# One 128-column stationary tile per batch in place of two 64-column tiles, in the score products of an attention layer

## The chip, the cores and the metric

The kernel runs on one core of one Trainium2 chip. The metric is the device time of one execution, in microseconds (us); the median of three runs is the number that a change is judged by.

## The reference, cut to what matters

The kernel computes one decoder block over 32 batches of 64 rows of width 256: a causal cross-attention, then a self-attention, then a quantised MLP. Only the scores of the self-attention are touched. It has 16 query heads of width 128 that share 4 key heads, four query heads to each:

```python
B, N, D = (2, 256, 256)      # of the parameters; here x is (32, 64, 256)
H, HKV, HD = (16, 4, 128)
...
q = q * cq + rotate_half(q) * cq
k = k * ck + rotate_half(k) * ck
k = jnp.repeat(k, G, axis=1)
v = jnp.repeat(v, G, axis=1)
scores = jnp.einsum('bhnd,bhmd->bhnm', q, k) * scale
attn = jax.nn.softmax(scores, axis=-1)
out = jnp.einsum('bhnm,bhmd->bhnd', attn, v)
```

For one batch and one head the scores are a 64x64 product over a head width of 128.

## The kernel before, in words

All instructions are written out by hand for each engine, and semaphores order them; no planner is involved. The work falls into three phases. Phase 1 is the cross-attention (0 to about 118 us of the profile), phase 2 the self-attention (118 to about 416 us), phase 3 the MLP, whose first parts are spread into phase 2 and whose rest runs after it. The 32 batches are worked on in four chunks (`CHUNKS`) of eight (`CB`), that is 512 rows. Within a chunk phase 2 loops over eight pairs of heads (`PAIRS`), so there are 32 turns of its loop in all.

In one turn TensorE does the following, in this order (function `phase_2` of TensorE, from L1558): `weight_v` (L1456, its products on L1465: probabilities times values, for a pair finished earlier, in row tiles of 64 rows); then the scores of the present pair (L1573 to L1578); then `project_o` and `project_q`, which go through the helper `three_passes` (L1217 to L1219: a product with both operands split into a high and a low part, three matmuls with 512 moving columns each); then four transposes of the probabilities of the present pair (helper `transpose`, L392), for which it waits on `p2_p`; and whatever else the turn has late in it. In the first turn of all there is a projection of phase 1 (`project`, L1305) right behind the scores, and the first two turns have no `weight_v`.

The scores of a pair go into one PSUM bank, number 3: 128 partitions, of which the upper 64 belong to one head of the pair (`e` = 0) and the lower 64 to the other (`e` = 1), times eight batches of 64 keys. The stationary operand of each product is the queries `qT_sb` (head width on the partitions), the moving one the keys `kT`; both are plain fp32, and each such product is executed as two pairs of a weight load (LDWEIGHTS) and a MATMUL. So a turn has 8 batches x 2 heads x 2 = 32 loads and 32 matmuls.

The queries get into `qT_sb` by VectorE, in `evacuate_q` (L916): it multiplies a PSUM bank of 128x512 by the cosines and writes the half of `qT_sb` that belongs to that head of the pair, through the view `qT2`. When the scores are there, VectorE takes their maximum (L1134), subtracts it (L1136), ScalarE makes the exponential (L802), and VectorE sums (L1147), inverts (L1149) and scales (L1151); the end of L1151 is `p2_p`. ScalarE then copies the transposed probabilities out of PSUM (L816). VectorE also writes the low half of the attention output (`o_low`, L1014) into a layout with several strides.

Two parts of phase 1 use the same kinds of tiles and are read beside the scores: `attend` (L1283) has 128x64 stationary column tiles in pairs as well, with 34 moving columns, and `first_q` at the kernel's start uses `three_passes` with 256 moving columns. `turn_rounded` (L389) transposes 16-bit data.

Of the kernel before, what the change touches and what calls it, by code (L numbers as in the profile page):

```python
# [38 lines left out]
BATCH, SQ, D = 32, 64, 256  # L39
# [6 lines left out]
CB = CR // SQ  # L46
# [31 lines left out]
def build(nc, x, ctxT, x_wqT, x_wkT, x_wvT, x_woutT, a_wq, a_wk, a_wv, a_wo, f_norm, f_wgvT, f_woutT,  # L78
          c_ident, c_causal, c_cosq, c_cosk, out):
    es = ExitStack()  # L80
    with es:
        def sb(name, shape, dt=F32):
            return es.enter_context(nc.sbuf_tensor(name, shape, dt))
# [36 lines left out]
        qT_sb = sb("qT_sb", [P, 1024])  # L120
# [26 lines left out]
        with ExitStack() as p2:  # L147
            def sb2(name, shape, dt=F32):
                return p2.enter_context(nc.sbuf_tensor(name, shape, dt))
            kT = sb2("kT", [P, AG, CR])  # L150
# [18 lines left out]
        psum = es.enter_context(nc.psum_tensor("psum", [P, 8, 512], F32))  # L169
# [117 lines left out]


        qT1 = qT_sb[:, :].rearrange("p (m r) -> p m r", m=KD)
        qT2 = qT_sb[:, :].rearrange("p (e b q) -> p e b q", e=2, b=CB)  # L290
        xwq_raw = pT_sb[:, 0, 0:KD * D].rearrange("p (k n) -> p k n", k=KD)
        s2_sb = sc_sb[:, 0, CR:2 * CR]
        yT_sb = sc_sb[:, 1, :].rearrange("p (c r) -> p c r", c=KD)
# [26 lines left out]
        def attended(c, i, first):  # L320

            if i < 2:
                return [] if first else [(c - 1, AG - 1, i % 2)]
            return [(c, i // 2 - 1, i % 2)]
# [6 lines left out]
        def projected(c, i, first):  # L331

            if i < 4 and first:
                return [], []
            b, g = (c - 1, AG - 2 + i // 2) if i < 4 else (c, i // 2 - 2)
            h = GH * g + 2 * (i % 2)
            return ([(b, h), (b, h + 1)], []) if i == 3 else ([(b, h)], [(b, h + 1)])
# [53 lines left out]
        def transpose(dst, src, idn):  # L391
            return nc.tensor.matmul(dst, src, idn, start=True, stop=True, is_transpose=True)  # L392
# [821 lines left out]
        def _(pe):  # L1214
# [85 lines left out]
            def project(c, o):  # L1300
                pe.wait_ge(p1_oe, c * CT + o + 1)
                if c == 0 and o == 0:
                    pe.wait_ge(s_wout, 16 * KD)
                for k in range(KD):
                    last = nc.tensor.matmul(psum[:, 7, 0:D], xoT[:, k, :], xwout[:, k, :],  # L1305
                                            start=k == 0, stop=k == KD - 1)
                last.then_inc(p1_y, 1)
# [16 lines left out]
            def v_front_2(c, j):  # L1324
                pe.wait_ge(p2_qe, c * AH + j + 3)
                rs = slice(j * P, (j + 1) * P)
                for k in range(KD):
                    last = three_passes(bank(j % 2), hT_hi[:, k, rs], hT_lo[:, k, rs],
                                        wkv_hi[:, 1, k, :], wkv_lo[:, 1, k, :], k)
                last.then_inc(p2_v, 1)  # L1330
# [125 lines left out]
            def weight_v(c, g, s):  # L1456
                pe.wait_ge(p2_pe, c * PAIRS + 2 * g + 2)
                if g == 0:
                    pe.wait_ge(p2_ve, c * CT + 2 * s + 2)
                if s >= 1 or g >= 1:  # L1460
                    pe.wait_ge(p2_ol, (c * AG + g) * CT + 2 * s)
                for t in (2 * s, 2 * s + 1):
                    for e in range(2):
                        rows = slice(e * SQ, (e + 1) * SQ)
                        last = nc.tensor.matmul(psum[:, 4 + e, (t % 2) * 2 * P:(t % 2 + 1) * 2 * P],  # L1465
                                                v_sb[rows, t, g * AD:(g + 1) * AD], pT2[rows, g % 2, t, :],
                                                start=True, stop=True, skip_group_check=True)
                last.then_inc(p2_o, 1)

            def project_o(c, h):  # L1470
                g = h // GH
                pe.wait_ge(p2_ol, (c * AG + g) * CT + CT)
                for m in range(KD):
                    ms = slice(m * P, (m + 1) * P)
                    last = three_passes(bank(6 + m), wo_hi[:, h, ms], wo_lo[:, h, ms],
                                        oT_hi[:, g % 2, h % GH, :], oT_lo[:, g % 2, h % GH, :], h, AH)
                if h == AH - 1:
                    last.then_inc(p2_y, 1)
# [82 lines left out]
            def phase_2(c, first, more):  # L1561


                for i in range(PAIRS):
                    n = c * PAIRS + i
                    early, late = projected(c, i, first)
                    if first and i == 4:
                        pe.wait_ge(s_pieceused, N_ATT)

                    for b, g, s in attended(c, i, first):  # L1570
                        weight_v(b, g, s)
                    pe.wait_ge(p2_qe, c * AH + 2 * i + 2)
                    for b in range(CB):  # L1573
                        for e in range(2):
                            last = nc.tensor.matmul(  # L1575
                                psum[e * SQ:(e + 1) * SQ, 3, b * SQ:(b + 1) * SQ],
                                qT2[:, e, b, :], kT[:, i // 2, b * SQ:(b + 1) * SQ], start=True, stop=True,
                                skip_group_check=True)  # L1578
                    last.then_inc(p2_s, 1)
                    if first and i == 0:  # L1580
                        project(CHUNKS - 1, CT - 1)
                    if i == 4 and not first:
                        pe.wait_ge(p2_x, c * CT)
                    for b, h in early:
                        project_o(b, h)
                    if i == 0 and c >= 2:
                        turn_unit(2 * c - 4)
                    if i == 2 and c >= 2:
                        turn_unit(2 * c - 3)
                    if i == PAIRS - 1 and more:  # L1590
                        k_front_2(c + 1, 0)
                    elif i < PAIRS - 1:
                        project_q(c, 2 * i + 2)
                    turned = first and i == 3
                    if first and i == 3:
                        k_front_2(c, 3)
                    if i == PAIRS - 1 and more:
                        k_front_2(c + 1, 1)
                    elif i < PAIRS - 1 and not turned:
                        project_q(c, 2 * i + 3)  # L1600
                    if first and i == 2:
                        k_front_2(c, 2)
                    if i < 2 and first:
                        v_front_2(c, 2 * i)
                    if i == 0 and first:
                        v_front_2(c, 1)
                    if i == PAIRS - 1 and not more:
                        for b, h in late:
                            project_o(b, h)
                        gate_value(0, 0)  # L1610
                    pe.wait_ge(p2_p, n + 1)
                    if not (first and i == 0):
                        pe.wait_ge(p2_pe, n)
                    if i == 0 and c >= 2:
                        pe.wait_ge(p3_qe, 2 * c - 3)
                    if i == 2 and c >= 2:
                        pe.wait_ge(p3_qe, 2 * c - 2)
                    for j in range(CT):
                        last = transpose(psum[:, 2, j * P:(j + 1) * P],
                                         s2_sb[:, j * P:(j + 1) * P],  # L1620
                                         ident[:, :])
                    last.then_inc(p2_pT, 1)
                    if turned:
                        project_q(c, 2 * i + 3)
                    if i == 3 and not first:
                        transpose_y(c - 1)
                    if i < 2 and not first:
                        v_front_2(c, 2 * i)
                    if i < 2 and not (first and i == 0):
                        v_front_2(c, 2 * i + 1)  # L1630
                    if i == PAIRS - 1 and more:
                        k_front_2(c + 1, 2)
                        k_front_2(c + 1, 3)
                        project_q(c + 1, 0)
                        project_q(c + 1, 1)
                    if i < PAIRS - 1 or more:
                        for b, h in late:
                            project_o(b, h)
                    if i == PAIRS - 2 and more:
                        pe.wait_ge(p2_qe, c * AH + AH)  # L1640
                        transpose_rows(c + 1, 0, p2_hn, p2_hT)
# [68 lines left out]
```

## Time and profile before

| | |
|---|---|
| median of three runs | 499.29 us (498.83 to 499.52) |
| the profiled execution, its own time | 500.36 us |
| its span in the trace | 498.6 us |
| TensorE busy | 477.9 us, 96% of the span |
| granted TensorE clock, mean over the span | 0.997 |
| VectorE busy | 357.0 us, 72% |
| ScalarE, GpSimd busy | 218.0 us (44%), 197.6 us (40%) |

The 1.8 us between the span and the profiled execution's own time lie around the instructions of the program. In the rows below, PE is TensorE's matmul side and PEld its weight loads, which are recorded apart; DVE is VectorE, ACT ScalarE, POOL GpSimd. Matmuls are pipelined, so the durations of neighbouring ones overlap, and what one costs in a stream is read from start to start.

### The profile page before, as it was taken

To read this page: it belongs to the slowest core of one execution; us is meant where nothing else is said; L and a number is where in the kernel's file an instruction comes from. 1 tells how busy PE (TensorE), PEld (TensorE's weight loads), DVE (VectorE), ACT (ScalarE), POOL (GpSimd) and SP (SyncE) were. 2 spreads that over 40 slices of the span, in tenths; PEclk is the share of its full clock that TensorE was granted. 3 is DMA by queue.
4 is the path that set the end of the run, shared out by engine and by line. 5 is a ranking of instruction groups with operands and counts; after the bars stand their busy time and mean duration, and the time that the engine had idled before them with its cause. 6 is when DMAs were issued, how large, how long until landed. Compare 5 with 4: busy or idle time off the path is not lost.

```text
span 498.6 us, 10127 instructions
## 1 busy us (share of the span) xinstructions
PE 477.9 (96%) x4160; PEld 359.6 (72%) x4160; DVE 357.0 (72%) x760; ACT 218.0 (44%) x336; POOL 197.6 (40%) x190
## 2 busy tenths in 40 slices
PE   8699999999989999999999999999999999988996
PEld 3476767777767887777787778778777776654554
DVE  4877787775687974468885646987556876769995
ACT  4666565643553222233332333231333224356896
POOL 4333445260000699998324000140300052317896
PEclk9999999999999999999999999999999999998999
DMA  4725243420330011111000000000000000000112
GB/s 117 213 36 142 62 104 70 127 83 1 128 105 3 21 44 43 42 43 33 1 2 0 2 1 0 1 1 1 0 1 2 1 1 0 1 0 24 42 36 72
DMA packets 21341, 20.08 MB, mean 40 GB/s; under 512 B 9136, under 2 KB 17200, under 8 KB 21296
## 3 DMA queue, kind: packets, MB, share of 16 engines
q1 hardware_dynamic: 20832, 18.98, 13.7%
q8 instruction: 33, 0.54, 0.4%
q10 hardware_dynamic: 464, 0.46, 0.3%
q14 instruction: 12, 0.10, 0.1%
HBM read 15.76 MB, written 2.10 MB: 36 GB/s over the span
## 4 chain that ended last, share of the span: by engine, by line
PE 84%; DVE 9%; issue 2%; ACT 2%; POOL 1%; DMA 1%; ACTq 0%; POOLq 0%; DVEq 0%
PE psum L1217 17%; PE psum L1219 15%; PE psum L1218 15%; PE psum L392 8%; PE psum L1465 7%; PE psum L1575 7%; PE psum L1509 4%; PE psum L1305 3%; PE psum L1283 3%; PE psum L1373 2%; DVE hid L1073 2%; ACT pT_sb L646 1%; PE psum L1541 1%; PE psum L389 1%; DVE rowf L1078 1%
## 5 line engine op out<-in xcount | busy, mean ns | idle before, releaser
L1134 DVE TENSOR_REDUCE small<-psum 128x8 f32<-128x512 f32 x32 | 22.1, 690 | 65.2 <-PE psum L1575 65.1
L711 ACT CAST oT_hi<-psum 128x512 fp32r<-128x512 f32 x64 | 34.4, 589 | 67.8 <-PE psum L1465 67.6
L486 POOL TENSOR_TENSOR rstd<-veps,power 128x4 f32<-128x4 f32 (+1 forms) x11 | 13.8, 1253 | 115.7 <-DVE mv L864 115.7
L1217 PE MATMUL psum<-oT_hi,wo_hi 128*128 128x512 f32 x128 | 55.7, 435 | 0.0
L1217 PE MATMUL psum<-hT_hi,wq_hi 128*128 128x512 f32 x128 | 51.3, 400 | 0.1
L1219 PE MATMUL psum<-oT_lo,wo_hi 128*128 128x512 f32 x128 | 50.9, 397 | 0.0
L916 DVE TENSOR_TENSOR qT_sb<-psum,cosq 128x512 f32<-128x512 f32 x64 | 43.8, 684 | 9.7 <-PE psum L1219 9.5
L1218 PE MATMUL psum<-oT_hi,wo_lo 128*128 128x512 f32 x128 | 50.6, 396 | 0.0
L816 ACT COPY pT_sb<-psum 128x512 f32<-128x512 f32 x32 | 18.8, 588 | 72.2 <-PE psum L392 72.2
L1219 PE MATMUL psum<-hT_lo,wq_hi 128*128 128x512 f32 x128 | 50.1, 391 | 0.0
L1218 PE MATMUL psum<-hT_hi,wq_lo 128*128 128x512 f32 x128 | 50.0, 391 | 0.0
L1014 DVE TENSOR_TENSOR oT_lo<-psum,oT_hi 128x512 fp32r<-128x512 f32 x64 | 43.2, 680 | 5.6 <-ACT oT_hi L711 5.6
L802 ACT ACTIVATE sc_sb<-sc_sb 128x512 f32<-128x512 f32 x32 | 20.2, 633 | 49.0 <-DVE sc_sb L1136 49.0
L392 PE MATMUL psum<-ident,sc_sb 128*128 128x128 f32 x288 | 39.6, 273 | 1.3 <-DVE sc_sb L1151 1.0
L1575 PEld LDWEIGHTS psum<-kT,qT_sb 128*64 128x64 f32 x1024 | 32.4, 138 | 10.9 <-issue 9.8
L392 PEld LDWEIGHTS psum<-ident,sc_sb 128*128 128x128 f32 x288 | 33.7, 140 | 6.8 <-DVE sc_sb L1151 1.9
L1575 PE MATMUL psum<-kT,qT_sb 128*64 128x64 f32 x1024 | 36.9, 225 | 0.6 <-DVE qT_sb L916 0.6
L1465 PE MATMUL psum<-pT_sb,v_sb 64*128 64x256 f32 x256 | 36.3, 402 | 0.5 <-DVE oT_lo L1014 0.5
L1509 PE MATMUL psum<-wgv,uT_sb 128*128 128x512 bf16 x128 | 31.4, 386 | 5.2 <-DVE hid L1073 5.2
L552 POOL TENSOR_TENSOR sc_sb<-sc_sb,norm_w 128x256 f32<-128x256 f32 x16 | 12.2, 769 | 59.1 <-DVE sc_sb L1050 59.1
L528 POOL TENSOR_SCALAR stage<-stage,winv 128x512 f32<-128x512 f32 x12 | 24.1, 2012 | 18.7 <-DVE winv L1029 18.7
L542 POOL TENSOR_SCALAR hidr<-hid,rowf 128x512 f32<-128x512 f32 x31 | 21.1, 692 | 25.3 <-DVE rowf L1087 19.2
(154 smaller groups left out, 1073.8 us busy)
## 6 DMA issues: line engine op xcount, KB each, us to landing
stage<-a_wq SPq DMA_DIRECT2D x8, 256.0 KB, 3.5
stage<-a_wo SPq DMA_DIRECT2D x8, 256.0 KB, 3.3
wgv<-f_wgvT SPq DMA_DIRECT2D x4, 512.0 KB, 3.8
stage<-f_wgvT SPq DMA_DIRECT2D x8, 256.0 KB, 2.6
out<-xres SPq DMA_DIRECT2D x16, 128.0 KB, 1.7
xres<-x SPq DMA_DIRECT2D x3, 512.0 KB, 4.6
kbd<-kraw SPq DMA_DIRECT2D x48, 32.0 KB, 2.1
wdown<-f_woutT SPq DMA_DIRECT2D x4, 256.0 KB, 4.2
```

The costliest lines, as they stand in the source:

```text
L392: return nc.tensor.matmul(dst, src, idn, start=True, stop=True, is_transpose=True)
L528: nc.gpsimd.tensor_scalar(st, st, winv[:, which:which + 1], 1.0, ALU.mult, ALU.min).then_inc(s_pq, 1)
L711: nc.scalar.copy(o_rows(oT_hi, g, s, e), bank(4 + e).rearrange("p (t h q) -> p t h q", t=2, h=GH)).then_inc(p2_oh, 1)
L916: nc.vector.tensor_tensor(qT2[:, h % 2, :, :], bank(h % 2).rearrange("p (b k) -> p b k", b=CB), per_batch(cosq), ALU.mult).then_inc(p2_qe, 1)
L1014: nc.vector.tensor_tensor(o_rows(oT_lo, g, s, e), bank(4 + e).rearrange("p (t h q) -> p t h q", t=2, h=GH), f32(o_rows(oT_hi, g, s, e)), A ...
L1134: nc.vector.tensor_reduce(small[:, 4, 0:CB], ps, AX.X, ALU.max).then_inc(p2_mx, 1)
L1217: nc.tensor.matmul(dst, w_hi, m_hi, start=k == 0, stop=False)
L1218: nc.tensor.matmul(dst, w_lo, m_hi, start=False, stop=False)
L1219: return nc.tensor.matmul(dst, w_hi, m_lo, start=False, stop=k == nk - 1)
L1465: last = nc.tensor.matmul(psum[:, 4 + e, (t % 2) * 2 * P:(t % 2 + 1) * 2 * P], v_sb[rows, t, g * AD:(g + 1) * AD], pT2[rows, g % 2, t, :], ...
L1509: last = nc.tensor.matmul(bank(b), uT_sb[:, t % SLOTS, k * P:(k + 1) * P], wgv[:, k, c0:c0 + HALF], start=k == 0, stop=k == KD - 1)
L1575: last = nc.tensor.matmul(psum[e * SQ:(e + 1) * SQ, 3, b * SQ:(b + 1) * SQ], qT2[:, e, b, :], kT[:, i // 2, b * SQ:(b + 1) * SQ], start=Tr ...
```

## The change

The queries of a pair are laid out in `qT_sb` batch by batch, the two heads of a batch side by side (64 columns each), in place of one head's eight batches and then the other's. The scores of one batch are then one product with a 128-column stationary tile that fills all 128 partitions of the bank's 64 columns, in place of two products with 64 columns each. VectorE's write on L916 goes through the new `qT2` and so steps over the other head's 64 columns between batches.

```diff
-        qT2 = qT_sb[:, :].rearrange("p (e b q) -> p e b q", e=2, b=CB)
+        qT2 = qT_sb[:, :].rearrange("p (b e q) -> p e b q", e=2, b=CB)
+        qT_pair = qT_sb[:, :].rearrange("p (b n) -> p b n", b=CB)
...
                     for b in range(CB):
-                        for e in range(2):
-                            last = nc.tensor.matmul(
-                                psum[e * SQ:(e + 1) * SQ, 3, b * SQ:(b + 1) * SQ],
-                                qT2[:, e, b, :], kT[:, i // 2, b * SQ:(b + 1) * SQ], start=True, stop=True,
-                                skip_group_check=True)
+                        last = nc.tensor.matmul(psum[:, 3, b * SQ:(b + 1) * SQ], qT_pair[:, b, :],
+                                                kT[:, i // 2, b * SQ:(b + 1) * SQ], start=True, stop=True)
                     last.then_inc(p2_s, 1)
```

## Rows read from the trace of the kernel before

**Rows 1.** The page: busy time by engine, and the chain by engine.
```profile
PE 477.9 (96%) x4160; PEld 359.6 (72%) x4160; DVE 357.0 (72%) x760; ACT 218.0 (44%) x336; POOL 197.6 (40%) x190
...
PE 84%; DVE 9%; issue 2%; ACT 2%; POOL 1%; DMA 1%; ACTq 0%; POOLq 0%; DVEq 0%
```

**Rows 2.** Stretch; length; busy us (count) of PE, PEld, DVE, ACT, POOL; PEclk, DMA.
```profile
117.80:415.70 297.90, 296.33 (x2333) 234.71 (x2333) 207.69 (x433) 98.00 (x172) 101.33 (x73) 1.00 0.06 20
200.95:212.04 11.09, 11.09 (x82) 8.78 (x80) 5.35 (x9) 3.47 (x6) 10.76 (x7) 1.00 0.16 47
```

**Rows 3.** TensorE's longest wait in phase 2: total us, times, longest.
```profile
PE psum L392 <- DVE sc_sb L1151: 1.0, 1, 1.0
```

**Rows 4.** The scores' line: counts and durations (ns), and who waited for it.
```profile
L1575 PEld LDWEIGHTS psum<-kT,qT_sb x1024: 132/138/139, 117.9 to 415.5; 128*64 128x64 f32 x171
...
  DVE small L1134: 65.1, 27
```

**Rows 5.** The chain by time (start, us, what): one turn, the last.
```profile
201.02 1.08 PE psum L1575 x32
202.10 0.42 PE psum L1217
202.53 0.23 PE psum L1218
...
414.65 1.08 PE psum L1575 x32
```

**Rows 6.** Timeline of weight loads, start and us, around the scores of one turn.
```profile
200.95 0.14 PEld L1575 LDWEIGHTS psum<-kT,qT_sb 128*64 128x64 f32 x2 [0.33 <-issue]
...
200.95 0.20 PEld L1575 LDWEIGHTS psum<-kT,qT_sb 128*64 128x64 f32 x4 [0.33 <-issue]
...
200.95 1.01 PEld L1575 LDWEIGHTS psum<-kT,qT_sb 128*64 128x64 f32 x32 [0.33 <-issue]
202.03 0.19 PEld L1217 LDWEIGHTS psum<-oT_hi,wo_hi 128*128 128x128 f32 x1
202.14 0.19 PEld L1218 LDWEIGHTS psum<-oT_hi,wo_lo 128*128 128x128 f32 x1
```

**Rows 7.** Timeline of weight loads of the cross-attention's `attend`.
```profile
36.02 1.01 PEld L1283 LDWEIGHTS psum<-vbd,pT_sb 128*64 128x64 f32 x32 [0.37 <-issue]
```

**Rows 8.** The chain again: a run of twelve fp32 transposes.
```profile
227.27 1.31 PE psum L392 x12
```

**Rows 9.** Timeline of weight loads at the start, 256 moving columns: first and fourth.
```profile
11.49 0.19 PEld L1219 LDWEIGHTS psum<-hT_lo,xwq_hi 128*128 128x128 f32 x1
...
11.85 0.19 PEld L1219 LDWEIGHTS psum<-hT_lo,xwq_hi 128*128 128x128 f32 x1
```

**Rows 10.** Timeline of the matmuls behind the same scores.
```profile
202.36 0.40 PE L1218 MATMUL psum<-oT_hi,wo_lo 128*128 128x512 f32 x1
```

**Rows 11.** Timeline of one turn: scores read, probabilities done, transposes begun.
```profile
202.15 0.69 DVE L1134 TENSOR_REDUCE small<-psum 128x8 f32<-128x512 f32 x1 [5.53 <-PE psum L1575]
...
205.22 0.69 DVE L1151 TENSOR_TENSOR sc_sb<-sc_sb,small 128x512 f32<-128x512 f32 x1
...
206.05 0.14 PEld L392 LDWEIGHTS psum<-ident,sc_sb 128*128 128x128 f32 x1
```

**Rows 12.** Timeline of an earlier turn, where the load waits for the probabilities.
```profile
138.76 0.69 DVE L1151 TENSOR_TENSOR sc_sb<-sc_sb,small 128x512 f32<-128x512 f32 x1
...
139.50 0.37 PEld L392 LDWEIGHTS psum<-ident,sc_sb 128*128 128x128 f32 x2
139.73 0.27 PE L392 MATMUL psum<-ident,sc_sb 128*128 128x128 f32 x1
```

**Rows 13.** Two lines of VectorE: counts and durations (ns).
```profile
L916 DVE TENSOR_TENSOR qT_sb<-psum,cosq x64: 678/682/694, 113.6 to 412.3; 128x512 f32<-128x512 f32 x64
...
L1014 DVE TENSOR_TENSOR oT_lo<-psum,oT_hi x64: 678/680/692, 139.4 to 428.3; 128x512 fp32r<-128x512 f32 x64
```

**Rows 14.** The chain again: eight 16-bit transposes.
```profile
439.01 0.46 PE psum L389 x8
```

## The prediction

> **What bounds the kernel now.** I read the page first. TensorE is busy for 96% of the span and carries 84% of the chain that ended last, VectorE 9% [rows 1]. Then the stretches: in phase 2, from 117.8 to 415.7 us, where all instructions of the change lie, TensorE's matmuls fill 296.33 of 297.90 us at a granted clock of 1.00, which is the 2.4 GHz level, and VectorE fills 207.69. In one turn of the loop, 11.09 us long, TensorE is busy throughout and VectorE for 5.35 us [rows 2]. TensorE's longest wait for another engine in all of phase 2 is 1.0 us, once [rows 3]. VectorE, the other way round, waits 65.1 us for the scores, in 27 turns [rows 4]. So a microsecond that is added to TensorE's work in a turn, or taken from it, moves the end by that microsecond, 32 times over, until the work of VectorE or ScalarE becomes the later one.
>
> The scores take 1,024 weight loads, 32 in every turn, each with its matmul [rows 4]. In the chain they stand as 1.08 us a turn, in the turn at 201 us as in the last one, and the product right behind them takes 0.42 us where the next takes 0.23 [rows 5].
>
> **What sets the pace of the scores.** The first two loads of a turn, one for each column tile, end 0.14 us after they began; the first four have ended after 0.20 us. So a tile's second load begins about 0.06 us behind its first. All 32 have ended after 1.01 us: a tile takes a load and a matmul every (1.01 - 0.14) / 15 = 0.058 us, and its neighbour does the same beside it [rows 6]. `attend` has the same 64-column loads but 34 moving columns in place of 64, and its 32 loads take 1.01 us too [rows 7]. So the moving columns don't set this pace, the loads do. The forecast stands on this row: a tile takes 0.058 us for 64 fp32 columns, and the moving columns are hidden beside the next load.
>
> **What a 128-column fp32 load costs.** Where two of them meet with nothing in between, the second begins 0.11 us behind the first, at 202.14 after 202.03 [rows 6]. That is about twice the gap of the 64-column loads, and nothing loads beside them, since this tile is the whole array. Twice the pace of a 64-column tile would be 0.116 us. I take 0.112 us for a load with 64 moving columns hidden beside it, nearer the gap of 0.11, which is that of the same load. No row has this very shape, so I bound it. From below: twelve fp32 transposes with a 128x128 tile each come every 1.31 / 12 = 0.109 us [rows 8]. From above: the products with 256 moving columns at the kernel's start have loads of the same kind at 11.49 and, three later, at 11.85, one every 0.120 us, and have four times the columns to hide [rows 9].
>
> **The change part by part.**
>
> *The scores themselves.* Before: from the first load of the block, at 200.95 [rows 6], to the second product behind it, at 202.36 [rows 10], are 1.41 us. They are made of 0.93 us of loads at the pace of 0.058, 0.15 us in which the column tiles run empty before the first whole-array load at 202.03, 0.11 for that load, and 0.23 for the first product (the last 0.01 is rounding). After: sixteen loads of 128 columns, and then L1217's own, which is of the same kind and can hide behind no more than 64 moving columns. From the first to the second 0.11; then 15 x 0.112 = 1.68; 0.11 for L1217's load; 0.23 for its product, the distance of such products in the chain [rows 5]. That is 2.13 us. The emptying between column tiles and whole array is in the 1.41 and not in the 2.13, so it is accounted for; that between `weight_v` and the scores stays. Difference: +0.72 less the 0.01 of rounding, +0.71 us a turn, x 32 = +22.7 us. The same with the lower bound of 0.109: +0.67 and +21 us; with the upper of 0.120: +0.83 and +27 us. The first two turns have no `weight_v` ahead of the scores; I count them alike, and either could be off by 0.2 us.
>
> The Trainium skill has a rule that speaks against this change (TensorE: Matmul & The Clock Gate, LDWEIGHTS): a weight load takes the number of stationary columns divided by 1.2, in ns, so 107 ns for 128 columns, whatever the number of rows. With that for all seventeen loads the estimate for a turn is +0.64 us, and 519.8 us in all; the pace in rows 6 lies a little above this rule, and I keep to the rows.
>
> *The softmax behind the scores.* The last score product begins at 200.95 + 0.93 = 201.88, VectorE at 202.15; its probabilities are ready at 205.22 + 0.69 = 205.91, and the transposes' load begins at 206.05 [rows 11]. In an earlier turn that load does have to wait; it begins 0.05 us after the probabilities (138.76 + 0.69 to 139.50) and the transpose at 139.73 [rows 12], 0.23 behind, as if nothing had been late. So the margin is 0.14 - 0.05 = 0.09 us. With the emptying gone, TensorE's next work stands 0.15 us closer behind the last score, so the load comes about 0.06 us late. But a load needs 0.11 us and has a product of 0.23 to hide behind: 0.12 to spare. I take nothing for this; at most it is 0.06 x 32 = 2 us.
>
> *VectorE's write of the queries.* L916 will write runs of 64 numbers with gaps, in place of 512 in a row. L1014 writes a layout with several strides in 680 ns, L916 its plain one in 682 [rows 13]. So nothing; the cover is VectorE's 5 us free in a turn [rows 2], and without it the cost would be 64 times whatever the write gained in length.
>
> *Removed and unchanged.* Of L1575, 512 loads and 512 matmuls go. No DMA, wait or semaphore moves. Phases 1 and 3 run as before. A longer turn makes nobody else late: the other engines wait longer.
>
> Sum: +22.7 us. Against the profiled execution's own 500.36 us this is 523.1. That execution lies 1.07 us above the median of the runs; from the median, 499.29 + 22.7 = 522.0 us.
>
> **The rivals.**
>
> *Faster: the whole array is loaded as quickly as its two halves are now.* At present 128 columns get into the array every 0.058 us, through two tiles at once [rows 6]. If a whole-array load could use both ways, a turn would take 16 x 0.058 + 0.11 + 0.23 = 1.27 us against 1.41: -0.14 x 32 = -4.6 us, 494.7 us. For it: a 128-column load need not be long, as 16-bit transposes come every 0.46 / 8 = 0.058 us [rows 14]. Against it: fp32 loads of 128 columns last 0.19 us and follow each other by 0.11, those of 64 columns last 0.14 and follow by 0.06 [rows 4, 6]. It decides if a load's pace is below (1.41 - 0.34) / 16 = 0.067 us. The Trainium skill (TensorEngine Tiling (Array Packing), Restrictions) says that column tiling switches Fast Weight Load off, so this change might bring it back; but its page TensorE: Matmul & The Clock Gate (Weight-path perf modes) grants it only to data that are not FP32, and by that the rival falls away. I give it 0.07.
>
> *Slower still: load and product take turns.* If a whole-array load could not run beside the product before it, a load and its product would take up to 0.11 + 0.058 = 0.168 us, a turn 16 x 0.168 + 0.34 = 3.03, and 32 turns +52 us: 551 us. Against it: 256 moving columns and a load fit into 0.120 us at the kernel's start, which leaves no room for 0.11 of load in sequence [rows 9]. 0.04.
>
> *No difference.* TensorE's loss would have to be hidden, or the tile be split again into what it was. Nothing in rows 2 and 3 could hide it, and the new line names one 128-column tile. 0.01.
>
> **How the numbers follow.** The forecast has 0.88, at 522.0 us; its own range is +21 to +27 + 2, 520.3 to 528.3. The range that I state, 519 to 528, takes in the two bounds of the load and a microsecond below them for the two odd turns and the scatter of the runs; it leaves out the rivals. About 0.2% is what a measurement of this kernel can tell from no change, and all cases but the third rival lie beyond it: faster 0.07, within 0.2% 0.01, slower 0.92.
>
> **What the profile of the changed kernel would show.** L1575 with 512 loads of the form 128*128, each some 190 ns, and 512 matmuls; 16 of them as 1.8 to 1.9 us in the chain; loads 0.11 us apart inside the block; L1217's first load right behind the last score product and not 0.15 us later; L1134's wait for the scores longer by some 0.6 us a turn; L916 still at 0.68 us; phase 2 longer by 22 to 23 us, phases 1 and 3 as long as now. I am wrong if the loads come less than 0.07 or more than 0.13 us apart, or if TensorE's wait for L1151 grows past a few us in all: then the softmax chain, not the loads, sets part of the loss.

## The result, and the profile after

The changed kernel takes 523.84 us (median of four runs, 523.03 to 524.24) against 499.40 for the kernel before in the same comparison: a ratio of 1.0483, 95% interval 1.0467 to 1.0499. It is slower by some 24 us, and the forecast of 522.0 us with its range of 519 to 528 holds. The profiled execution took 523.03 us, with a span of 521.2.

The page of the changed kernel, busy time by engine and two of the costliest groups. (The change adds one line high up in the kernel, so L1217 to L1219 are now L1218 to L1220, L392 is L393, L910 is L911, L916 is L917, L1014 is L1015 and L1151 is L1152; the scores keep L1575.)

```profile
PE 501.1 (96%) x3648; PEld 383.8 (74%) x3648; DVE 357.0 (68%) x760; ACT 217.9 (42%) x336; POOL 199.0 (38%) x190
...
L1135 DVE TENSOR_REDUCE small<-psum 128x8 f32<-128x512 f32 x32 | 22.1, 692 | 88.2 <-PE psum L1575 88.2
L1575 PEld LDWEIGHTS psum<-kT,qT_sb 128*128 128x128 f32 x512 | 59.6, 191 | 10.7 <-issue 9.6
```

512 instructions fewer on each side of TensorE, VectorE's busy time the same to 0.1 us, and VectorE's wait for the scores up from the 65.1 us of [rows 4] to 88.2. The loads of L1575 now last 191 ns. That is the forecast's outline. The block itself, by the timeline of loads in one turn, in three windows (the first three loads, the first alone, the last fourteen with what follows), and VectorE's first look at the scores, the maximum:

```profile
195.52 0.41 PEld L1575 LDWEIGHTS psum<-kT,qT_sb 128*128 128x128 f32 x3 [0.33 <-issue]
...
195.52 0.19 PEld L1575 LDWEIGHTS psum<-kT,qT_sb 128*128 128x128 f32 x1 [0.33 <-issue]
...
195.74 1.64 PEld L1575 LDWEIGHTS psum<-kT,qT_sb 128*128 128x128 f32 x14
197.30 0.19 PEld L1218 LDWEIGHTS psum<-oT_hi,wo_hi 128*128 128x128 f32 x1
197.41 0.19 PEld L1219 LDWEIGHTS psum<-oT_hi,wo_lo 128*128 128x128 f32 x1
197.65 0.19 PEld L1220 LDWEIGHTS psum<-oT_lo,wo_hi 128*128 128x128 f32 x1
...
197.56 0.69 DVE L1135 TENSOR_REDUCE small<-psum 128x8 f32<-128x512 f32 x1 [3.70 <-PE psum L1575]
```

One load is over after 0.19 us and three after 0.41: 0.11 us each. Sixteen loads lie between 195.52 and 197.30, (197.30 - 195.52) / 16 = 0.111 us, where 0.112 was assumed, and L1218's load follows at that pace with no gap for an emptying of the array. From the first load to the second product behind the block, which begins at 197.65 with L1220's load, are 2.13 us, the 2.13 of the sum, against 1.41 before [rows 6, 10]. Counted over the trace, this distance is 2.11 to 2.13 in all 32 turns, and the difference 0.705 in all of them but the second, where it is 0.56: 22.4 us in all.

VectorE begins its maximum 2.04 us after the first load (197.56), and began 1.20 us after it before (202.15 after 200.95) [rows 6, 11]. That is 0.84 us later, while L1218's load comes only 0.70 us later (1.78 after 1.08). So TensorE's next work stands 0.14 us closer behind the scores; 0.15 was assumed.

The chain of two turns, the next one beginning at 207.48:

```profile
195.59 1.93 PE psum L1575 x16
197.52 0.28 PE psum L1218
197.81 0.24 PE psum L1219
...
207.48 1.94 PE psum L1575 x16
```

The same turn of the kernel before:

```profile
189.93 1.08 PE psum L1575 x32
191.01 0.43 PE psum L1217
```

That turn takes 207.48 - 195.59 = 11.89 us, and took 201.02 - 189.93 = 11.09 [rows 5]. This is 0.80 more, not 0.71. Most turns are longer by 0.68 to 0.72 us; eight are longer by 0.75 to 0.80, and one by 1.16. In these nine TensorE waits for something that VectorE makes behind the scores. The timeline of this turn:

```profile
200.63 0.69 DVE L1152 TENSOR_TENSOR sc_sb<-sc_sb,small 128x512 f32<-128x512 f32 x1
...
201.24 0.68 DVE L917 TENSOR_TENSOR qT_sb<-psum,cosq 128x512 f32<-128x512 f32 x1
201.32 0.40 PE L1220 MATMUL psum<-hT_lo,wq_hi 128*128 128x512 f32 x1
201.38 0.54 PEld L393 LDWEIGHTS psum<-ident,sc_sb 128*128 128x128 f32 x4
201.56 0.60 PE L393 MATMUL psum<-ident,sc_sb 128*128 128x128 f32 x4
201.84 0.68 DVE L1015 TENSOR_TENSOR oT_lo<-psum,oT_hi 128x512 fp32r<-128x512 f32 x1
201.98 0.19 PEld L1218 LDWEIGHTS psum<-wkv_hi,hT_hi 128*128 128x128 f32 x1
```

The transposes' load (L393, 201.38) begins 0.06 us behind the product ahead of it, as the prediction worked out, and loses nothing: the transpose still comes 0.24 us behind that product. But the load behind the transposes, of the next projection of values (the moving operand is named first, so `wkv_hi,hT_hi` is `v_front_2`), waits on the semaphore `p2_qe` until VectorE has written the queries (201.24 + 0.68 = 201.92) and begins 0.06 us after that. In the kernel before the corresponding rows are:

```profile
194.74 0.68 DVE L916 TENSOR_TENSOR qT_sb<-psum,cosq 128x512 f32<-128x512 f32 x1
...
195.51 0.19 PEld L1217 LDWEIGHTS psum<-wkv_hi,hT_hi 128*128 128x128 f32 x1
```

There the queries were ready at 195.42 and the load came at 195.51, at TensorE's own time, with 0.09 - 0.05 = 0.04 us to spare. This second reader of VectorE's chain was not in the prediction. It stands behind the transposes in four of the nine turns. In three others, the last of a chunk, it is a projection of keys that waits on `p2_ke` for VectorE's write of the keys ahead of it:

```profile
186.65 0.68 DVE L911 TENSOR_TENSOR kT<-psum,cosk 128x512 f32<-128x512 f32 x1
...
187.39 0.19 PEld L1218 LDWEIGHTS psum<-hT_hi,wkv_hi 128*128 128x128 f32 x1
```

The remaining two are the third and the fourth turn of all, in which TensorE waited for VectorE's chain before the change too: the next turn's `weight_v` for the low half of the output (L1014, 0.5 us in both kernels), and the transposes for the probabilities, 1.0 us before [rows 3] and 1.1 after.

From the first score load (117.9) to the last block's (437.1) the trace has 319.1 us where the kernel before has 296.7: 22.4 more over 31 turns, of which 31 x 0.705 = 21.9 are the blocks. The rest, 0.5 us, is the eight turns with 0.6 in all and the one of 1.16, in which VectorE's L1152 took 1.07 us in place of 0.69 (why is open; the kernel before has one such instruction too, at 224.64, and there it cost nothing), less some 0.3 by which the first two turns, without `weight_v`, grew less than the others, and 0.01 to 0.02 in each of many turns. The last block adds its own 0.7: 23.1 us in phase 2.

### The profile page after: what moved, and what is told of

It is laid out like the page before. It is cut to its first block, busy times and chain, and to the rows that moved or that the text cites. A ratio compares the mean times of both kernels' runs of the same rounds, so it can differ in the third digit from the quotient of the medians.

```text
span 521.2 us, 9103 instructions
## 1 busy us (share of the span) xinstructions
PE 501.1 (96%) x3648; PEld 383.8 (74%) x3648; DVE 357.0 (68%) x760; ACT 217.9 (42%) x336; POOL 199.0 (38%) x190
## 4 chain that ended last, share of the span: by engine, by line
PE 79%; DVE 9%; SPq 3%; ACT 2%; issue 2%; POOL 2%; DMA 2%; ACTq 0%; DVEq 0%; POOLq 0%
PE psum L1218 15%; PE psum L1220 14%; PE psum L1219 14%; PE psum L1575 12%; PE psum L1466 7%; PE psum L393 6%; PE psum L1510 3%; PE psum L1284 2%; PE psum L1306 2%; SPq L428 2%; DVE hid L1074 2%; PE psum L1374 1%; DVE rowf L1079 1%; DMA xres<-x 1%; PE psum L1542 1%
## 5 line engine op out<-in xcount | busy, mean ns | idle before, releaser
L1135 DVE TENSOR_REDUCE small<-psum 128x8 f32<-128x512 f32 x32 | 22.1, 692 | 88.2 <-PE psum L1575 88.2
L1575 PEld LDWEIGHTS psum<-kT,qT_sb 128*128 128x128 f32 x512 | 59.6, 191 | 10.7 <-issue 9.6
L1575 PE MATMUL psum<-kT,qT_sb 128*128 128x64 f32 x512 | 63.8, 278 | 0.6 <-DVE qT_sb L917 0.6
L1218 PE MATMUL psum<-oT_hi,wo_hi 128*128 128x512 f32 x128 | 55.1, 430 | 0.0
L1218 PE MATMUL psum<-hT_hi,wq_hi 128*128 128x512 f32 x128 | 51.2, 400 | 0.0
L1220 PE MATMUL psum<-oT_lo,wo_hi 128*128 128x512 f32 x128 | 50.7, 396 | 0.0
L1219 PE MATMUL psum<-oT_hi,wo_lo 128*128 128x512 f32 x128 | 50.6, 395 | 0.0
L917 DVE TENSOR_TENSOR qT_sb<-psum,cosq 128x512 f32<-128x512 f32 x64 | 43.8, 685 | 9.1 <-PE psum L1220 8.8
L1220 PE MATMUL psum<-hT_lo,wq_hi 128*128 128x512 f32 x128 | 50.0, 391 | 0.0
L1219 PE MATMUL psum<-hT_hi,wq_lo 128*128 128x512 f32 x128 | 50.0, 391 | 0.0
L1015 DVE TENSOR_TENSOR oT_lo<-psum,oT_hi 128x512 fp32r<-128x512 f32 x64 | 43.3, 681 | 5.6 <-ACT oT_hi L712 5.6
L393 PE MATMUL psum<-ident,sc_sb 128*128 128x128 f32 x288 | 39.6, 273 | 1.5 <-DVE sc_sb L1152 1.1
L393 PEld LDWEIGHTS psum<-ident,sc_sb 128*128 128x128 f32 x288 | 33.7, 140 | 7.4 <-DVE sc_sb L1152 2.6
L1466 PEld LDWEIGHTS psum<-pT_sb,v_sb 64*128 64x128 f32 x256 | 22.1, 186 | 12.3 <-issue 10.5
```

The lines of the kernel that those rows point to most:

```text
L917: nc.vector.tensor_tensor(qT2[:, h % 2, :, :], bank(h % 2).rearrange("p (b k) -> p b k", b=CB), per_batch(cosq), ALU.mult).then_inc(p2_qe, 1)
L1015: nc.vector.tensor_tensor(o_rows(oT_lo, g, s, e), bank(4 + e).rearrange("p (t h q) -> p t h q", t=2, h=GH), f32(o_rows(oT_hi, g, s, e)), A ...
L1135: nc.vector.tensor_reduce(small[:, 4, 0:CB], ps, AX.X, ALU.max).then_inc(p2_mx, 1)
L1218: nc.tensor.matmul(dst, w_hi, m_hi, start=k == 0, stop=False)
L1219: nc.tensor.matmul(dst, w_lo, m_hi, start=False, stop=False)
L1220: return nc.tensor.matmul(dst, w_hi, m_lo, start=False, stop=k == nk - 1)
```

## The experiments

**The layout alone.** New `qT2`, the loop of the kernel before:

```diff
-        qT2 = qT_sb[:, :].rearrange("p (e b q) -> p e b q", e=2, b=CB)
+        qT2 = qT_sb[:, :].rearrange("p (b e q) -> p e b q", e=2, b=CB)
```

> The queries in the new layout (both heads of a batch side by side), but the scores still as two 64-column tiles per batch. Theory (all of the loss is in the weight loads of the wide tile): VectorE's write costs the same, L916 at 0.68 us, and the time is that of the kernel before, 499.4 us within 0.2%. Rival (the strided write, or the softmax chain behind it, has a part in the loss): L916 above 0.70 us and the time 0.5% or more above the kernel before, 502 us or more.

Measured: 499.99 us against 499.64, ratio 1.0007, interval 0.9995 to 1.0019. VectorE's line:

```profile
L916 DVE TENSOR_TENSOR qT_sb<-psum,cosq x64: 679/683/692, 113.2 to 411.9; 128x512 f32<-128x512 f32 x64
```

683 ns against 682 [rows 13]. The layout has no part in the loss.

**The changed kernel again.** No edit.

> The changed kernel once more, in more rounds, for the size of the loss. The block of scores is 0.705 us longer in each of the 32 turns, which is 22.6 us; some turns lose a further 0.08 us. Theory (loads, and a small part from TensorE's waits for VectorE): a ratio of 1.046 to 1.049, 522.5 to 524 us. Rival (a further loss that the profile does not show, as the medians differ by 24.4 us and the spans by 22.6): 1.050 or more.

Measured: 524.29 us against 499.64, ratio 1.0498 (1.0482 to 1.0514). This lies between the 1.049 of the theory and the 1.050 of the rival, and the interval holds both, so the medians do not decide. The blocks take the same 2.11 to 2.13 us. The profile spans 521.9 us and that of the run above 497.3; the 24.6 between them is all in the profile, as 1.2 us ahead of the first score load (118.6 after 117.4), 22.6 from there to the last block's first load, and 0.8 behind it, of which 0.7 is that block.

**Twice the moving columns** (the edit is shown shortened).

```diff
-  matmul(psum[:, 3, b * SQ:(b + 1) * SQ], qT_pair[:, b, :], kT[:, i // 2, b * SQ:(b + 1) * SQ])
+  w = b // 2 * 2
+  matmul(psum[:, 3, w * SQ:(w + 2) * SQ], qT_pair[:, b, :], kT[:, i // 2, w * SQ:(w + 2) * SQ])
```

> The wide tile, with 128 moving columns (the keys of two batches) in place of 64 in each product; each product overwrites part of its neighbour's scores, so the scores of half the batches are those of the wrong queries. Theory (the load sets the pace, the product hides beside it): loads still 0.111 to 0.116 us apart, block under 1.9 us, 523 to 526 us in all. Rival (the product's columns set the pace, or load and product take turns): the products have 0.053 us more each, the loads come 0.16 us apart, and 16 x 32 of them add 27 us: 551 us.

Measured: 525.60 us, ratio 1.0524 (1.0507 to 1.0540). The timeline of loads:

```profile
196.29 1.86 PEld L1576 LDWEIGHTS psum<-kT,qT_sb 128*128 128x128 f32 x16 [0.33 <-issue]
198.07 0.19 PEld L1218 LDWEIGHTS psum<-oT_hi,wo_hi 128*128 128x128 f32 x1
```

Again 198.07 - 196.29 = 1.78 us for sixteen loads. 128 moving columns are hidden as fully as 64, and the total is 1.3 us above that of the changed kernel, not 27. The rival in which load and product take turns is out, and with it any price for moving columns up to 128.

**Half of the batches wide.** Batches 0 to 3 in two tiles each, 4 to 7 as in the changed kernel:

```diff
+                        if b >= CB // 2:
+                            last = nc.tensor.matmul(psum[:, 3, b * SQ:(b + 1) * SQ], qT_pair[:, b, :],
+                                                    kT[:, i // 2, b * SQ:(b + 1) * SQ], start=True, stop=True)
+                            continue
                         for e in range(2):
```

> Four batches of a turn in column tiles, then four with the wide tile; new layout of the queries. Theory (each wide load costs its own time): from the first load to the second product behind the block 0.47 for the tiles, 0.15 for their emptying, 0.11 + 7 x 0.111 for the wide loads, 0.11 + 0.23 for what follows, 1.84 us against 1.41, so +0.43 x 32 = 14 us, 513 us. Rival (a fixed price of the change of tile, one per block, rather than one per load): as much as with eight wide batches, 523 us, or as little as none, 499 us.

Measured: 515.91 us, ratio 1.0322 (1.0303 to 1.0341).

```profile
194.66 0.55 PEld L1580 LDWEIGHTS psum<-kT,qT_sb 128*64 128x64 f32 x16 [0.33 <-issue]
195.28 0.97 PEld L1576 LDWEIGHTS psum<-kT,qT_sb 128*128 128x128 f32 x8
196.16 0.19 PEld L1218 LDWEIGHTS psum<-oT_hi,wo_hi 128*128 128x128 f32 x1
```

The tiles take 195.28 - 194.66 = 0.62 us with the emptying, the wide loads 196.16 - 195.28 = 0.88, or 0.11 each. To the second product behind are 1.85 us, 1.84 expected: the loss goes by the load. The time is 16 us above the kernel before, where the blocks make 14 and 513 us was expected; again some 2 us more than the blocks alone.

**16-bit operands, wide tile and column tiles.** In both, `qT_sb` and `kT` are written and read through a bfloat16 view; the first has the changed loop, the second the one before. Of the edit only the new views are shown.

```diff
+        qT_h = qT_sb[:, :].bitcast(BF16)[:, 0:1024]
+        kT_h = kT[:, :, :].rearrange("p g n -> p (g n)").bitcast(BF16).rearrange("p (g n) -> p g n", g=AG)[:, :, 0:CR]
```

> Changed kernel, but queries and keys of the self-attention scores are rounded to bfloat16 as VectorE writes them, so each score product is one load and one matmul. It changes the precision of the scores. Theory (it is the fp32 load of 128 columns that is slow): 8 loads a turn, 0.058 us apart or less, as in the 16-bit transposes, from the first load to the second product behind at most 0.8 us against 1.41 before: -0.6 x 32, 480 us or less. Rival (a 128-column tile loads slowly whatever the type, 0.11 us): 8 x 0.111 + 0.11 + 0.23 = 1.23 us, 494 us.

> The kernel before with the same rounding to bfloat16, scores in two 64-column tiles per batch: 16 loads a turn, 8 in each tile. It changes the precision of the scores. Theory: a 64-column tile still takes about 0.058 us a load, 8 x 0.058 + 0.15 + 0.11 + 0.23 = 0.95 us, -0.46 x 32, 485 us; so with 16-bit data the wide tile is the faster one, by some 5 us, the opposite of fp32. Rival (the wide tile loses by its shape, not by its load): this one is faster than the wide one.

Measured: 478.28 us for the wide tile, ratio 0.9578 (0.9555 to 0.9602), and 481.47 for the column tiles, 0.9641 (0.9625 to 0.9658). The loads of the wide one, first in windows on its first load and its first two:

```profile
185.71 0.10 PEld L1577 LDWEIGHTS psum<-kT,qT_sb 128*128 128x128 bf16 x1 [0.33 <-issue]
...
185.71 0.11 PEld L1577 LDWEIGHTS psum<-kT,qT_sb 128*128 128x128 bf16 x2 [0.33 <-issue]
...
185.71 0.29 PEld L1577 LDWEIGHTS psum<-kT,qT_sb 128*128 128x128 bf16 x8 [0.33 <-issue]
185.93 0.19 PEld L1220 LDWEIGHTS psum<-oT_hi,wo_hi 128*128 128x128 f32 x1
```

And of the tiles, first two loads of each tile and all:

```profile
186.02 0.14 PEld L1577 LDWEIGHTS psum<-kT,qT_sb 128*64 128x64 bf16 x4 [0.33 <-issue]
...
186.02 0.33 PEld L1577 LDWEIGHTS psum<-kT,qT_sb 128*64 128x64 bf16 x16 [0.33 <-issue]
186.39 0.19 PEld L1219 LDWEIGHTS psum<-oT_hi,wo_hi 128*128 128x128 f32 x1
```

Eight wide 16-bit loads take 185.93 - 185.71 = 0.22 us. The second begins only 0.01 to 0.02 us behind the first, which has no product to wait for yet; the following ones come every 0.03. That is no longer the pace of the load: 128 moving 16-bit columns take 0.058 us [rows 14], so the 64 of a score product take half of that, 0.029, and the loads are hidden beside them. In the column tiles the loads of a tile come every 0.03 us as well, the second of a tile too. Here the load and the product of 64 columns would take about the same, and no run separates them, since none has fewer moving columns; a 64-column 16-bit load takes at most 0.03. My 0.058 for it was wrong by a factor of two, and the expected time 3.5 us too long. The Trainium skill (TensorE: Matmul & The Clock Gate, Weight-path perf modes) says that the fast weight load needs 128 columns and data that are not FP32. The traces agree: from a first load to the next in the same tile are 0.11 us for fp32 of 128 columns, 0.06 for fp32 of 64, 0.03 for 16-bit data of 64, and 0.01 to 0.02 for 16-bit data of 128.

The sign holds: with 16-bit data the same change of tile gains 3 us, as the wide load costs nothing beside its product and the emptying is saved; with fp32 it loses 24. A block of the wide form is shorter by 0.37 - 0.22 = 0.15 us, which would be 4.7 us; between the first and the last block 2.8 are left, as TensorE waits more for the other engines in some turns (its loads wait 5.4 us for the probabilities, and 4.6 with the tiles). Both kernels are faster than either fp32 one because each product is one load and matmul in place of two, at the price of rounded queries and keys.

**A later softmax, first try.** In the kernel before, ahead of L1134:

```diff
+                    for k in range(4):
+                        nc.vector.memset(small[:, 7, 4 * k:4 * k + 4], 0.0)
```

> The kernel before with four small writes on VectorE between the arrival of the scores and their maximum, some 0.2 us more in the softmax chain; they write numbers that nothing reads. Theory (in the changed kernel the chain from scores to queries stands closer to TensorE's next work, and the turns with 0.08 us extra are those where a projection behind the transposes waits for VectorE's write of the queries): TensorE stalls in those turns by about 0.2 us and at the transposes by less than 0.1 us, 1 to 5 us in all, 500.5 to 504.5 us. Rival (VectorE's five free us in a turn cover it): the time of the kernel before within 0.2%, and no turn longer.

Measured: 499.62 us, ratio 1.0006 (0.9991 to 1.0020). VectorE's timeline:

```profile
202.07 0.07 DVE L1135 MEMSET small<- 128x4 f32 x2 [5.48 <-PE psum L1577]
202.08 0.68 DVE L1136 TENSOR_REDUCE small<-psum 128x8 f32<-128x512 f32 x1
```

The reduction starts beside the writes. They moved the end of the chain by only 0.04 us in most turns, so the margin of 0.04 was not passed. The run doesn't decide between the two theories.

**A later softmax, second try.**

```diff
+                    nc.vector.tensor_reduce(small[:, 7, 0:2], ps[:, 0:2, :], AX.X, ALU.max)
                     nc.vector.tensor_reduce(small[:, 4, 0:CB], ps, AX.X, ALU.max).then_inc(p2_mx, 1)
```

> The kernel before with one more maximum on VectorE ahead of the softmax's own, over two of the eight batches, some 0.28 us; its result is read by nobody. The four small writes of the run before this one moved the chain by only 0.04 us. Theory (the margin of the softmax chain is 0.09 us, plus 0.12 that a late load can hide, and 0.03 to 0.04 for the projections that wait for VectorE's queries): the load of the transposes 0.19 us late and 0.07 us lost in some 20 turns, 0.2 us lost in the turns with such a projection, 2 to 5 us in all, 502 to 505 us. Rival (VectorE is 5 us a turn ahead, and a later chain costs nothing): 499.7 us within 0.2%.

Measured: 502.40 us, ratio 1.0039 (1.0024 to 1.0054), about 1.9 us. VectorE in a turn with a projection of values behind the transposes:

```profile
195.66 0.69 DVE L1152 TENSOR_TENSOR sc_sb<-sc_sb,small 128x512 f32<-128x512 f32 x1
196.27 0.68 DVE L916 TENSOR_TENSOR qT_sb<-psum,cosq 128x512 f32<-128x512 f32 x1
```

And TensorE's loads in it:

```profile
196.06 0.19 PEld L1220 LDWEIGHTS psum<-hT_lo,wq_hi 128*128 128x128 f32 x1
196.40 0.47 PEld L392 LDWEIGHTS psum<-ident,sc_sb 128*128 128x128 f32 x4 [0.16 <-DVE sc_sb L1152]
197.00 0.19 PEld L1218 LDWEIGHTS psum<-wkv_hi,hT_hi 128*128 128x128 f32 x1
```

L1218's load comes 0.05 us after the queries (196.27 + 0.68). Eleven turns are longer by 0.14 to 0.18 us, or 0.30 in one of them, and they include all nine that the changed kernel lengthened by 0.75 and more. The others, in most of which the transposes' load comes late (22 waits, 5.3 us in all), are as long as before. So a late load of the transposes is hidden, a little better than I expected, and the late queries are not. VectorE's idle 5 us in a turn did not cover them.

**Operands exchanged** (the edit is shown shortened).

```diff
+  t = b % 2
+  matmul(psum[t * SQ:(t + 1) * SQ, 3, b // 2 * P:(b // 2 + 1) * P],
+         kT[:, i // 2, b * SQ:(b + 1) * SQ], qT_pair[:, b, :])
```

> Queries as in the changed kernel, operands exchanged: the keys of a batch are the stationary 64 columns, in column tiles for even and odd batches, and the 128 query columns of the pair move. The scores then lie transposed, and the softmax runs over the wrong axis. 16 loads of 64 columns a turn, 8 in each tile, each with 128 fp32 columns that stream in 0.107 us. Theory (in a tile the longer of load and stream sets the pace; 64-column loads take 0.055 us): the stream sets it, 8 x 0.110 + 0.15 + 0.11 + 0.23 = 1.37 us, as before or 0.04 less, 498 to 500 us. Rival (128 columns moving cost as little as 64 in every form): 8 x 0.058 and the rest, 0.95 us, 485 us.

Measured: 499.14 us, ratio 0.9986 (0.9975 to 0.9997). The matmuls:

```profile
190.89 1.09 PE L1576 MATMUL psum<-qT_sb,kT 128*64 128x128 f32 x16
191.91 0.50 PE L1218 MATMUL psum<-oT_hi,wo_hi 128*128 128x512 f32 x1
192.25 0.40 PE L1219 MATMUL psum<-oT_hi,wo_lo 128*128 128x512 f32 x1
```

192.25 - 190.89 = 1.36 us to the second product, 1.37 expected. Here 64-column loads meet 128 moving columns, and the stream sets the pace: (191.91 - 190.89 - 0.15) / 8 = 0.109 us. In each tile it is the longer of load and stream, both ways round.

## Why the prediction was right, and where it was not

*What bounds the kernel.* TensorE in phase 2, and what is added to it adds to the end. The added 0.705 us a block came out as 22.4 us between the first and the last block. Held.

*The pace of the scores, and the load of 128 columns.* Assumed 0.112 us, measured 0.111. The moving columns don't enter: 128 in place of 64 change nothing, half of the wide loads make 0.43 of the 0.71 us, and 64-column tiles with 128 moving columns turn the bound around. The faster rival (both ways into the array at once) needed less than 0.067; 16-bit data of 128 columns load that fast, 0.01 to 0.02 us behind each other, and fp32 does not. One premise was weaker than it looked: the bound from above took a row of another type [rows 9]. Those operands are declared fp32r, and 256 of their columns pass in 0.120 us, while 128 plain fp32 columns take 0.109 in the run with exchanged operands. So that row had about twice as much to hide as a score product, and not four times. The bound stood all the same.

*The emptying of the array.* 0.15 us between the column tiles and the next whole-array load, gone from the changed block, seen again in the half-wide block (0.62 against 0.47) and in the 16-bit pair (0.37 against 0.22). Held.

*The softmax behind the scores.* This step failed in part. That the transposes' load would be 0.06 us late and cost nothing held in most turns. But I looked for one reader of VectorE's chain and there are more. In four turns the projection of values behind the transposes waits for the queries that VectorE writes after the probabilities; it had 0.04 us to spare and not the 0.14 it would have needed. In three turns a projection of keys waits for the keys in the same way. And in two TensorE had waited for VectorE's chain already before the change. Each of the nine loses about 0.08, 0.7 us in all, and the run with one more maximum on VectorE lengthened the same nine. The prediction had up to 2 us for this in its range, put down to the wrong wait.

*VectorE's write.* Nothing, measured alone. Held.

*The sum.* 522.0 was forecast, 523.84 and 524.29 measured. Blocks at 0.705 in each of 32 turns are 22.6, and with the 0.5 of the other differences this makes 23.1; the measured ratios say 23.3 to 25.7. About 1 us is not accounted for. In part it may be phase 1, where the program is the same: the first score load comes at 117.4 to 118.6 us in the four profiles with the loop before in fp32, and at 118.0 to 119.3 in the seven others. One interval there, between two score blocks of phase 1 near 80 us, lasts 8.05 to 8.3 us in all of those seven, 7.4 in three of the four and 7.8 in the fourth; its chain leads back to GpSimd's splitting of weights and to their transfers. But another interval moves the other way, and the scatter of single profiles is as large as what is sought. Why it should depend on the loop of phase 2 stays open; no run varied the transfers. So the forecast came within 0.4% partly because terms that it did not name, the waits and this 1 us, are small.

## What to carry to other kernels

Before merging two column tiles into one, look at the type: in fp32 a 128-column load takes twice the time of a 64-column one (0.111 and 0.058 us here), and the two halves loaded side by side cost only the shorter; if the moving side is short (64 columns here) the load is the whole price. Fewer instructions are no gain in that case. Where an engine's result is needed later by another, list every wait behind it with the margin of each; a gain or loss of 0.1 us shows only at the narrowest, and idle time elsewhere in the turn says nothing about it.

## What the runs showed that I had not expected

A 64-column load of 16-bit data in a column tile takes at most 0.03 us and not the 0.058 of fp32, so it is at least twice as fast even without 128 columns; at 128 columns in one tile the next load comes 0.01 to 0.02 us behind the first, in place of 0.11. And some short instructions of VectorE cost it almost nothing: four writes of four numbers to a partition, two of them seen as 0.07 us in the trace, delayed the chain behind them by 0.04 us in all.
